# First attention loads issued at the end of the projection stage, with buffers shared by both stages

**Profiler page.** One profiled execution on the slowest core, in us unless ns is written; L12 is line 12 of the kernel. 1 busy time (PEld: TensorE's weight loads), 2 busy tenths in 40 slices (PEclk: granted clock), 3 DMA queues, 4 the chain that ended last, 5 costly groups with the idle time before them and its releaser, 6 DMA issues. The chain is left out here.

```text
span 3542.6 us, 49669 instructions
## 1 busy us (share of the span) xinstructions
PE 2584.5 (73%) x13164; PEld 1451.7 (41%) x13165; DVE 1874.3 (53%) x5111; ACT 1047.7 (30%) x1909; POOL 543.4 (15%) x495
## 2 busy tenths in 40 slices
PE   6688868667266678787799995744596458888697
PEld 3233345544143233333366664424364223333354
DVE  3577745512244676777455554895122446666543
ACT  3355532211012233333322111112132234444343
POOL 0000000230400433334100000232401200000111
PEclk9799978788668565657699997875698678788899
DMA  6322130122234211110000002000211351111000
GB/s 213 84 54 54 30 123 16 39 85 74 66 120 101 49 30 31 34 27 19 24 1 1 0 1 95 0 0 20 75 59 50 85 130 36 37 38 37 4 0 24
DMA packets 137650, 174.15 MB, mean 49 GB/s; under 512 B 20103, under 2 KB 120119, under 8 KB 136471
## 3 DMA queue, kind: packets, MB, share of 16 engines
q1 hardware_dynamic: 111702, 143.94, 14.6%
q0 software_dynamic: 13824, 16.93, 1.8%
q10 hardware_dynamic: 11968, 11.54, 1.0%
HBM read 108.21 MB, written 64.05 MB: 49 GB/s over the span
## 5 line engine op out<-in xcount | busy, mean ns | idle before, releaser
L1046 ACT ACTIVATE stage_E<-stage_S 128x513 f32<-128x513 f32 x800 | 470.3, 600 | 684.1 <-DVE stage_S L1014 330.1
L819 PE MATMUL stage_slot<-stage_KS,stage_QS 96*128 96x256 bf16 (+2 forms) x1280 | 439.9, 360 | 230.0 <-DMA stage_KS<-k_parts 72.2
L951 DVE TENSOR_REDUCE stage_mx<-stage_slot 128x1 f32<-128x512 f32 (+2 forms) x768 | 361.9, 510 | 119.3 <-PE stage_slot L819 110.8
L819 PEld LDWEIGHTS stage_slot<-stage_KS,stage_QS 96*128 96x128 bf16 x1280 | 128.3, 104 | 575.5 <-DVE stage_mx L947 219.4
L878 PE MATMUL stage_S<-stage_QS,stage_KS 104*128 104x257 bf16 (+1 forms) x1536 | 343.1, 318 | 17.3 <-ACT stage_E L1046 13.3
L795 PE MATMUL stage_AV<-stage_E,stage_VG 128*32 128x257 f32 (+1 forms) x3072 | 300.3, 482 | 14.8 <-ACT stage_E L1046 13.6
L947 DVE CUSTOM_DVE_ANT_0 stage_scr<-stage_slot,stage_G 128x257 f32<-128x257 f32 (+1 forms) x512 | 205.9, 423 | 113.3 <-PE stage_slot L819 82.7
L2215 PE MATMUL stage_gu<-stage_xT,FW 128*128 128x342 f32 x816 | 252.8, 453 | 0.0
L878 PEld LDWEIGHTS stage_S<-stage_QS,stage_KS 104*128 104x128 bf16 x1536 | 141.8, 108 | 126.5 <-ACT stage_E L1046 55.3
L296 PE MATMUL stage_tr<-ident,stage_ln_xn 114*128 114x114 f32 x144 | 33.0, 406 | 207.5 <-DVE stage_ln_xn L221 207.5
L2215 PEld LDWEIGHTS stage_gu<-stage_xT,FW 128*128 128x128 f32 x816 | 154.4, 191 | 67.3 <-issue 1.4
(11 more groups left out here) (292 smaller groups left out, 3980.4 us busy)
## 6 DMA issues: line engine op xcount, KB each, us to landing
stage_VG<-v_rows SPq DMA_DIRECT2D x48, 256.0 KB
stage_xs<-x_slots SPq DMA_DIRECT2D x44, 256.0 KB, 2.8
y_slots<-stage_ys ACTq DMA_DIRECT2D x44, 256.0 KB, 2.2
v_rows<-stage_vs SPq DMA_DIRECT2D x48, 228.0 KB
x_slots<-stage_zero SPq DMA_DIRECT2D x1, 10240.0 KB, 33.3
q_parts<-stage_part SPq DMA_DIRECT2D x36, 256.5 KB, 4.1
k_parts<-stage_part SPq DMA_DIRECT2D x36, 256.5 KB, 5.2
stage_QS<-q_parts SPq DMA_DIRECT2D x48, 192.4 KB
```

The source lines that it names most:

```text
L819: e.matmul(ps[0:qn, 0:hw], QS[w1][0:R0, j, q0:q0 + qn], KS[w1][0:R0, j, h0:h0 + hw], start=True, stop=True).then_inc(slot_ready, 1)
L951: e.tensor_reduce(mx[0:qn, i, j, h:h + 1], ps[0:qn, 0:hw], AX.X, ALU.max)\
L1046: e.activation(E[(r * NC + c) % 2 * GH + j][0:cn, :], S2[(r * N2 + s) % 2][0:cn, W0:W0 + T], ACT.Exp, scale=HD ** -0.5).then_inc(e_ready, 1)
```

**Old kernel.**

- median of 3 runs: 3538.08 us (3534.01 to 3542.62)
- profiled execution: 3544.37 us, span 3542.6 us, mean granted TensorE clock 0.814
- TensorE matmul busy: 2584.5 us, 73%
- VectorE busy: 1874.3 us, 53%
- ScalarE busy: 1047.7 us, 30%
- GpSimd busy: 543.4 us, 15%
- DMA: 174.15 MB, mean 49 GB/s

**Reference program.**

```python
h = _L0_tok_ref(x, ...)                     # softmax attention, no class token yet
h = concatenate([cls_tok, h], axis=1)
h = h + _L0_attn_ref(_layernorm(h), ...)    # linear attention
h = h + _L0_ffn_ref(_layernorm(h), ...)
h = h + _L1_attn_ref(_layernorm(h), ...)    # softmax attention, RoPE and ALiBi
h = h + _L1_ffn_ref(_layernorm(h), ...)
...
h = h + _L3_attn_ref(_layernorm(h), ...)    # softmax attention, 4 KV heads
h = h + _L3_ffn_ref(_layernorm(h), ...)

# one softmax attention (layer 1)
qkv = (x @ qkv_w.T).reshape(B, N, 3, H, D).transpose(2, 0, 3, 1, 4)
q, k, v = (qkv[0], qkv[1], qkv[2])
q = q * cos + _rotate_half(q) * sin         # RoPE, layer 1 only
k = k * cos + _rotate_half(k) * sin
attn = jnp.einsum('bhqd,bhkd->bhqk', q, k) * SCALE
attn = attn + alibi[None]                   # ALiBi, layer 1 only
w = jax.nn.softmax(attn, axis=-1)
out = jnp.einsum('bhqk,bhkd->bhqd', w, v)
return out.transpose(0, 2, 1, 3).reshape(B, N, C) @ proj_w.T + proj_b
```

**Modification.** The stack and value buffers, the one-hot rows and the semaphores that count their loads now belong to a `Stacks` object that lives across a projection and its attention. SyncE loads the one-hot rows at the projection's start, and ScalarE copies them into the four K stacks as its first work there; VectorE's clearing of the small value buffers moves there too. After its last store, SyncE issues the loads of units 0 to 3 inside the projection stage, once the stores of sequences 0 and 1 (for the values of units 0 and 1, sequence 0) have landed. With `keep` (first and third pair) the store buffers outlive the projection too, and the last stores are awaited only in the attention, ahead of later loads; in the second pair they are awaited behind the new loads. The ALiBi tables of the second pair are still loaded in the attention stage.

```diff
+        class Stacks:
...
+                self.QS = [self.sb(f"QS{w}", [P, GH, T], BF16) for w in range(self.NW)]
+                self.KS = [self.sb(f"KS{w}", [P, GH, T], BF16) for w in range(self.NW)]
+                self.VG = [self.sb(f"VG{r}", [P, NC - self.over, GH * VW]) for r in range(2)]
+                self.KL = [self.sb(f"KL{r}", [P, GH, VW], BF16) for r in range(2)]
+                self.VL = [self.sb(f"VL{r}", [P, GH * VW]) for r in range(2)]
+                self.over_rows = self.sb("over_rows", [P, GH + 1])
+                self.hot = self.sb("hot", [P, GH, 1])
...
+            def own_parts(self, sb):
+                self.parts = [[sb(f"part{n}_{r}", [P, KB, T], BF16) for n in range(3)] for r in range(2)]
+                self.vs = [sb(f"vs{c}", [TP, NH * VW]) for c in range(len(QCH))]
+
+            def load_qk(self, e, i, r, w):
+                for dst, src, many in ((self.QS, QSD, ((0, 1, 3), (1, 1, 2), (2, 1, 1))),
+                                       (self.KS, KSD, ((0, 3, 1), (0, 2, 1), (0, 1, 1)))):
+                    rows = src.rearrange("m b s (d g j) t -> (m b) s d g j t", d=HD, j=GH)[i, :, :, r]
+                    p0 = 0
+                    for s0, n, times in many:
+                        p1 = p0 + n * times * HD
+                        part = rows[s0:s0 + n] if times == 1 else rows[s0:s0 + 1].to_broadcast([times, HD, GH, T])
+                        e.dma_start(dst[w][p0:p1, :, :], part.rearrange("s d j t -> s d (j t)")).then_inc(stack_loaded[w], 16)
+                        p0 = p1
+
+            def load_v(self, e, i, r):
+                v = VD.rearrange("m b t c -> (m b) t c")
+                c0, cn = self.KCH[0]
+                full = len(self.KCH) - self.over
+                e.dma_start(self.VG[r][0:cn, 0:full, :],
+                            v[i, c0:c0 + full * cn, r * P:r * P + P].rearrange("(c t) f -> t c f", t=cn))\
+                    .then_inc(values_loaded[r], 16)
+                for j in range(GH * self.over):
+                    e.dma_start(self.VL[r][VW * j + VW - 1:VW * j + VW, VW * j:VW * j + VW],
+                                v[i, T - 1:T, r * P + VW * j:r * P + VW * j + VW]).then_inc(values_loaded[r], 16)
...
                 @block.scalar
                 def _(e):
+                    e.wait_ge(hot_in, 32)
+                    r0, r1 = ks.R0, ks.R0 + ks.RA
+                    for w in range(ks.NW):
+                        e.activation(ks.KS[w][r0:r1, :, :], ks.hot[r0:r1, :, :].to_broadcast([ks.RA, GH, T]), ACT.Copy)
                     e.wait_ge(attn_loaded[layer], 48)
                     if not rope:
                         e.sem_inc(q_used, 2)
...
                 @block.vector
                 def _(e):
+                    for r in range(2):
+                        e.memset(ks.KL[r][:, :, :], 0.0)
+                        m = e.memset(ks.VL[r][:, :], 0.0)
+                    m.then_inc(values_zero, 1)
                     e.sem_inc(v_used, 2)
...
@@ -528,9 +604,9 @@
                     if rope:
                         e.dma_start(cos[:, :], a["cos"]).then_inc(tab_in, 16)
                         e.dma_start(sin[:, :], a["sin"]).then_inc(tab_in, 16)
-                    for r in range(2):
-                        e.sem_inc(half[r], 1)
-                    e.sem_inc(v_out, 1)
+                    hot, over_rows = ks.hot, ks.over_rows
+                    e.dma_start(hot[ks.R0:ks.R0 + ks.RA, :, :], a["hot"][P - ks.R0 - ks.RA:P - ks.R0]).then_inc(hot_in, 16)
+                    e.dma_start(over_rows[:, :], a["over_rows"]).then_inc(hot_in, 16)
                     with e.Fori(0, B) as b:
...
                         for what, n in ORDER:
                             if what == "qk" and n % 2:
@@ -549,14 +625,25 @@
                                 q0, qn = QCH[n]
                                 e.wait_ge(v_used, 2 + (NV + 1) * b + n + 1)
                                 e.dma_start(VD.rearrange("m b t c -> b t m c")[b, q0:q0 + qn],
-                                            vs[n][0:qn, :].rearrange("p (m c) -> p m c", m=KB)).then_inc(v_out, 16)
+                                            vs[n][0:qn, :].rearrange("p (m c) -> p m c", m=KB)).then_inc(values_out, 16)
                     for r in range(2):
-                        e.wait_ge(half[r], B * SLOT_DMA + 1)
-                    e.wait_ge(v_out, B * 16 * NV + 1)
+                        e.wait_ge(parts_out[r], ks.parts_base + 2 * SLOT_DMA)
+                    ks.load_qk(e, 0, 0, 0)
+                    e.wait_ge(values_zero, ks.number + 1)
+                    e.wait_ge(values_out, ks.values_base + 16 * NV)
+                    ks.load_v(e, 0, 0)
+                    ks.load_qk(e, 0, 1, 1)
+                    ks.load_v(e, 0, 1)
+                    ks.load_qk(e, 1, 0, 2)
+                    ks.load_qk(e, 1, 1, 3)
+                    if not ks.keep:
+                        for r in range(2):
+                            e.wait_ge(parts_out[r], ks.parts_base + B * SLOT_DMA)
+                        e.wait_ge(values_out, ks.values_base + B * 16 * NV)
             st.close()
...
             with nc.Block() as block:
                 @block.sync
                 def _(e):
-                    e.dma_start(hot[R0:R1, :, :], a["hot"][P - R0 - RA:P - R0]).then_inc(hot_ready, 16)
-                    e.dma_start(over_rows[:, :], a["over_rows"]).then_inc(hot_ready, 16)
...
-                    load_qk(0, 0, 0, 0)
                     if alibi:
                         e.dma_start(D1[:, :], a["alibi_q"]).then_inc(tables_in, 16)
                         e.dma_start(D2[:, :], a["alibi_k"]).then_inc(tables_in, 16)
                         e.dma_start(slopes[:, :], a["slopes"]).then_inc(tables_in, 16)
                         e.dma_start(slopes_over[:, :], a["slopes_over"]).then_inc(tables_in, 16)
                         e.dma_start(DL[:, :], a["alibi_over"]).then_inc(tables_in, 16)
-                    load_qk(1, 0, 1, 1)
-                    if over:
-                        e.wait_ge(own, 2)
-                    load_v(0, 0, 0)
-                    load_v(1, 0, 1)
-                    load_qk(2, 1, 0, 2)
-                    load_qk(3, 1, 1, 3)
+                    for r in range(2):
+                        e.wait_ge(parts_out[r], ks.parts_base + B * ks.PART_DMA)
+                    e.wait_ge(values_out, ks.values_base + B * 16 * ks.NV)
+
+                    def load_qk(u, i, r, w):
+                        e.wait_ge(s2_ready, (u - NW + 1) * N2)
+                        ks.load_qk(e, i, r, w)
+
+                    def load_v(u, i, r):
+                        e.wait_ge(ou_ready, u + 1)
+                        ks.load_v(e, i, r)
+
                     with e.Fori(0, NU // NW - 1) as i:
...
                 @block.tensor
                 def _(e):
                     e.sem_inc(e_used, 2)
-                    e.wait_ge(own, 2)
...
                                 if s == 0:
                                     e.wait_ge(slot_used, 2 + n0)
-                                    if isinstance(u, int) and u == 0:
-                                        e.wait_ge(kh_ready, NW)
-                                    e.wait_ge(v_loaded[r], VLD * (pair + 1))
+                                    e.wait_ge(values_loaded[r], ks.v_loaded_base + VLD * (pair + 1))
...
-                    for r in range(2):
-                        e.memset(KL[r][:, :, :], 0.0)
-                        e.memset(VL[r][:, :], 0.0).then_inc(own, 1)
-                    e.wait_ge(hot_ready, 32)
+                    e.wait_ge(own, 2)
                     if alibi:
                         e.wait_ge(tables_in, 80)
                         e.sem_inc(g_used, 1)
...
@@ -1020,10 +1060,6 @@
                 def _(e):
                     e.sem_inc(e_ready, 2)
                     e.sem_inc(ou_ready, 2)
-                    e.wait_ge(hot_ready, 32)
-                    for w in range(NW):
-                        e.activation(KS[w][R0:R1, :, :], hot[R0:R1, :, :].to_broadcast([RA, GH, T]), ACT.Copy).then_inc(kh_ready, 1)
-
...
-        stage_qkv(2, True)
-        stage_attn(0, True)
+        ks = Stacks(1, 0, False)
+        stage_qkv(2, True, ks)
+        stage_attn(0, True, ks)
+        ks.mem.close()
```

More of the change, by code:

```diff
@@ L116, in build @@
         out_stored = sem("out_stored")
+        parts_out = [sem(f"parts_out{r}") for r in range(2)]
+        values_out = sem("values_out")
+        stack_loaded = [sem(f"stack_loaded{w}") for w in range(4)]
+        values_loaded = [sem(f"values_loaded{r}") for r in range(2)]
+        values_zero = sem("values_zero")
         tables_loaded = sem("tables_loaded")
@@ L376, in _, with __init__, sb @@
                         prefetch(e)
-        def stage_qkv(layer, rope):
+        class Stacks:
+            NW = 4
+            R0 = NSLOT * HD
+            RA = 2 * GH
+            NV = len(QCH)
+            PART_DMA = 16 * NPART
+            LD = 96
+            def __init__(self, number, k0, keep):
```

(95 more changed lines are left out.)

**Predicted.** No engine was taken to bound the kernel at the three handovers, where every compute engine stands still. Terms 3 + 0 + 9 + 17 = 29 us, less 2 us slack, gave 3565 us; range 3546 to 3582 us, 8 times in 10.

**After the run.** New time over old: 1.008, so slower.

The changed kernel took 3564.69 us (median of 4 runs, 3562.49 to 3567.07) against 3536.05 us before (median of 4, 3530.82 to 3542.62): 28.6 us longer, a ratio of 1.008 with a 95% interval of 1.0061 to 1.0099. The profiled execution took 3564.08 us (span 3562.3 us, clock 0.818).

A forecast was written before the change was run, and what follows sets the result against it.

The forecast's parts named there:

- four terms: Losses at the three handovers and projection starts: 3 + 0 + 9 + 17 = 29 us.
- slack: In the first batch of the projections: 2 us taken off the summed loss.
- SyncE issues four units' loads ahead of the barrier: End of projection: store wait of about 9 us goes, 24.2 us of issuing now stands ahead of the barrier.
- First and third handover: Projection to attention: first pair issues less, comes out even; third's first matmul near 2903 instead of 2900, 3 us lost.
- Second handover: Second pair: ALiBi tables issued only behind the barrier and the stack loads, about 9 us later.
- One-hot copies ahead of the projections: Each projection's start: ScalarE waits about 2 us, copies for 7.31 us; 5 to 6 us lost each, 17 us in all.
- rival on the fast side: Issuing at 0.4 us an instruction, copies hidden, 9 us saved three times: 3520 us; faster by over 0.2%, chance 0.09.

**Why the prediction was right, and where it was off.**

The forecast was slower, 3565 us; measured were 3564.69 us. It was built on the 3538.08 us of the first three runs before, so it was a loss of 27 us (29 us in four terms, less 2 us for slack); measured was a loss of 28.6 us. The four terms did not all come out as sized. A handover here is the time from the last work of a projection to VectorE's first maximum in the attention.

- **The main cause: SyncE issues four units' loads ahead of the barrier.** The forecast said that the wait for the last stores, about 9 us, would go, and 24.2 us of issuing would take its place. In the trace SyncE issued for 25.3 us at the third handover, and the barrier came 27.1 us after VectorE's last work instead of 8.9 us. With only unit 0 issued early and units 1 to 3 issued behind the barrier, the kernel took 3527.56 us, 37 us less than with all four ahead, where the whole measured loss was 28.6 us; the earlier issue of the tables, which follows the barrier, is part of those 37 us. This one placement is what makes the change slower rather than faster.
- **First and third handover, forecast 0 and 3 us, measured 2.3 and 4.2 us.** Right in kind, and the zero was too small. The forecast let the first pair come out even because it issues less. But its issuing took 23.4 us, where it had taken 20.9 us before. In all five traces in which the last stores were not awaited first, it took 22.7 to 23.9 us, also with the loads back behind the barrier; so the stores still under way, and not the place of the loads, go with the longer time.
- **Second handover, forecast 9 us, measured 15.2 us.** The mechanism was right and the size off: the ALiBi tables' issue moved from 12.4 to 25.3 us behind the last value addition, 12.9 us, and they took 2.3 us longer to land (17.3 against 15.0 us from the first table's issue to GpSimd's start). With the tables issued early in the changed kernel, GpSimd started with the barrier and this handover took 35.9 instead of 47.2 us; the kernel took 3557.5 us.
- **One-hot copies ahead of the projections, forecast 17 us (5 to 6 for each), 13.9 to 18 us in the traces.** The total was right, its parts were not. The first projection lost 7.3 us: the one-hot rows landed 4.9 us after their issue, not 2, and TensorE started 4.8 us late. The forecast had ScalarE needed only 3.75 us after the first matmul; but the signal by which ScalarE frees TensorE's result buffers stands behind its wait for the rows, so the first matmul waited for the rows as well. The third lost 3.7 us, less than forecast, since the rows landed 2.0 us after their issue there, and part of ScalarE's 5.0 us delay was taken up within the first sequence. With the copies put back into the attention the first and third projection were as short as before and the kernel took 3555.15 us, 9.5 us less by the medians.

So the terms add up to 36 us by the two traces and not to the forecast 29. The measured loss is 28.6 us, with an interval of 21.6 to 35.0 us by its ratio; the 7 us between are of the size by which a stretch that the change does not touch differed from one trace to another, and the runs do not settle them. That the total came out within a microsecond is luck: single terms were off by up to 6 us.

The rival on the fast side was 3520 us, with 9 us saved three times, no stalls in the issuing and the copies hidden. (Three times 9 us off 3538 is 3511; its 3520 comes out only with the tables' 9 us added back.) In the changed kernel none of the three came true: no handover got shorter, the issuing took 0.74 us a DMA at the third handover (34 in 25.3 us) where the rival had 0.4, and the copies cost 13.9 us or more. Waiting less for the stores does pay when nothing else is moved. With stores not awaited in two pairs and everything else back in its place the kernel took 3514.35 us, ratio 0.9936 to before: this part of the change is worth having, and the measured loss came from what was moved along with it. What remains there is the landing of the first K stack, 13.5 to 15.3 us after SyncE begins to issue unit 0, in the kernel before as in the two faster variants.

The Trainium skill, "DMA: Bandwidth & Descriptors", section "Queues, rings and completion order", states that on each DMA engine descriptors are consumed in ring order. The traces agree: the one-hot rows took 4.9 us when they were issued behind weights that were still arriving (26.93 to 31.85, with a DMA share of 1.09 from 26 to 30 us), and 2.0 us with a quiet queue (1138.71 to 1140.75 before). The same page, section "Anatomy of one DMA — SWDGE (gpsimd) path", puts the fixed cost of a DMA on the GpSimd path at about 2.0 us. The 2.0 us of the quiet case, measured here on SyncE's path, lie close to it.

**What to carry to other kernels.**

Before moving loads ahead of a barrier, add up how long the issuing engine needs to issue them, not only how long they take to land: the barrier waits for the issuer. Issue ahead of it at most what the next stage needs first, and leave the rest behind the barrier, where it overlaps with compute. Whether even the first unit is worth issuing early depends on what the barrier waits for: where the stores were not awaited, the first attention matmul came 16.6 and 16.7 us behind the last values with unit 0 issued early, and 17.5 and 16.6 us with nothing issued early; where they were awaited, 15.3 against 22.0 us. No run here joined the early unit 0 with the copies put back. When work is moved out of a shadow (the copies ran while everyone waited for DMA), check that the place it goes to has a shadow too.

**What the runs showed of the hardware.**

- A DMA issue on SyncE took 0.3 to 0.65 us where it did not stall, but the same three Q loads took from 1.9 to 7.3 us with loads and stores in flight; eight loads of single value rows took 3.8 us in the second handover after, and 8.9 us before. The issuing of four units took 20.9 and 24.2 us in the first and third handover before, and 23.4 and 25.3 us after.
- The last stores end slowly: before, with nothing else issued after 99.73 us, the DMA share was 0.40 to 0.41 at 89 to 144 GB/s from 101 to 105 us, where it had been 1.03 from 97 to 99 us. With all loads back behind the barrier and the stores of two pairs not awaited, it was 1.04 from 111 to 113 us, with the stack loads under way.

```profile
101.00:103.00 2.00, 0.00 (x0) 0.00 (x0) 0.00 (x0) 0.00 (x0) 0.00 (x0) 0.85 0.40 89
103.00:105.00 2.00, 0.00 (x0) 0.00 (x0) 0.00 (x0) 0.00 (x0) 0.00 (x0) 0.50 0.41 144
```

- In both rows above no engine does anything and the granted clock, the number before the DMA share, falls from 0.85 to 0.50 (1.2 GHz), after 1.00 up to 101 us. In all six traces it falls to 0.50 within the first handover, after the last matmuls of the projection and before the first of the attention. Shortening that handover from 26.5 to 17.3 us did not avoid it.
